# Fused two-layer block, scan stage: expert sum one slot later, lane denominators in the logarithm, last lane's products split between two engines

## What was changed

The sum of block k-2, no longer that of block k-1, stands in VectorE's slot k, and it stands between the products and the scores. The denominators 1, 2, 3, 4 of the lanes go into the scale of the logarithm: ScalarE does four logarithms of 128x4 in place of one of 128x16, and GpSimd's multiplication by the inverse denominators is gone. In slots of even batches GpSimd does the last lane's products as before; in slots of odd batches VectorE does all four lanes.

```diff
-            def rms_factor(k, b):
-
-                pool.wait_ge(s("zrs_done"), k + 1)
-                g.tensor_tensor(z_r[:, b % 2], z_rs[:, b % 2], inv_lane[:], ALU.mult).then_inc(s("zr_done"), 1)
-
             def scale_z(k, b):
                 pool.wait_ge(s("zr_done"), k + 1)
+
+                pool.wait_ge(s("xtok_done"), B + k)
                 g.tensor_tensor(zn[:].rearrange("p j (l d) -> p j l d", l=LANES),
...
                 if before2:
-                    rms_factor(k - 2, (b - 2) % B)
                     scale_z(k - 2, (b - 2) % B)
                     new_state(k - 2, (b - 2) % B)
                 if ahead:
                     sum_inputs(k + 1, (b + 1) % B)
-                    last_product(k + 1, (b + 1) % B)
+                    if b % 2 == 1:
+                        last_product(k + 1, (b + 1) % B)
...
             def rsqrt(k, b):
                 act.wait_ge(s("zms_done"), k + 1)
-                a.activation(z_ln[:, b % 2], z_ms[:, b % 2], ACT.Ln, scale=1.0 / LD).then_inc(s("zln_done"), 1)
-                act.wait_ge(s("zln_done"), k + 1)
-                a.activation(z_rs[:, b % 2], z_ln[:, b % 2], ACT.Exp, scale=-0.5).then_inc(s("zrs_done"), 1)
+
+                for lane in range(LANES):
+                    a.activation(z_ln[:, b % 2, :, lane], z_ms[:, b % 2, :, lane], ACT.Ln,
+                                 scale=float((1 + lane) ** 2) / LD).then_inc(s("zln_done"), 1)
+                act.wait_ge(s("zln_done"), LANES * (k + 1))
+                a.activation(z_r[:, b % 2], z_ln[:, b % 2], ACT.Exp, scale=-0.5).then_inc(s("zr_done"), 1)
...
             def products(k, b):
 
+                lanes = LANES - 1 if b % 2 == 0 else LANES
                 dve.wait_ge(s("left_tok_cp"), k + 1)
                 left = bank[1][:].rearrange("p (j l d) -> p j l d", j=TB, l=LANES).unsqueeze(3)
-                right = x_tok[:, b].rearrange("p j (m d) -> p j m d", m=LANES)[:, :, 0:LANES - 1].unsqueeze(2)
-                tt(prod[:, b % 2, :, :, 0:LANES - 1], left.broadcast_to([P, TB, LANES, LANES - 1, LD]),
-                   right.broadcast_to([P, TB, LANES, LANES - 1, LD]), ALU.mult).then_inc(s("prod_done"), 1)
+                right = x_tok[:, b].rearrange("p j (m d) -> p j m d", m=LANES)[:, :, 0:lanes].unsqueeze(2)
+                tt(prod[:, b % 2, :, :, 0:lanes], left.broadcast_to([P, TB, LANES, lanes, LD]),
+                   right.broadcast_to([P, TB, LANES, lanes, LD]), ALU.mult).then_inc(s("prod_done"), 1)
 
             def scores(k, b):
                 dve.wait_ge(s("prod_done"), k + 1)
-                dve.wait_ge(s("last_prod"), k + 1)
+                if b % 2 == 0:
+                    dve.wait_ge(s("last_prod"), k // 2 + 1)
...
                 if this:
                     products(k, b)
+
+                if summed:
+                    expert_sum(*summed)
+                if this:
                     scores(k, b)
                     score_max(k, b)
                     softmax_shift(k, b)
-                if summed:
-                    expert_sum(*summed)
                 if this:
                     exp_sum(k, b)
                     mix_values(k, b)
...
-            for lev in range(LEVELS - 1):
-                for j in range(B):
-                    slot(lev * B + (j + 1), (j + 1) % B, summed=(lev, j))
+            for n in range(1, E1 * B + 1):
+                slot(n, n % B, summed=divmod(n - 2, B) if n >= 2 else None)
             for k in range(1, B):
-                slot((LEVELS - 1) * B + k, k)
+                slot((LEVELS - 1) * B + k, k, summed=(E1 - 1, B - 1) if k == 1 else None)
```

More of the change, by code:

```diff
@@ L122, in build @@
         ones = sb("ones", [P, P])
-        inv_lane = sb("inv_lane", [P, TB, LANES])
         x = sb("x", [P, NT, P])
@@ L246, in build @@
         z_ln = sb("z_ln", [P, 2, TB, LANES])
-        z_rs = sb("z_rs", [P, 2, TB, LANES])
         z_r = sb("z_r", [P, 2, TB, LANES])
@@ L279, in build @@
             "left_tok_cp sum_done prod_done last_prod score_done smax_done ssub_done sexp_done ssum_done v_mm "
-            "mix_done mix2_done z_done zsq_done zms_done zln_done zrs_done "
+            "mix_done mix2_done z_done zsq_done zms_done zln_done "
             "zr_done zn_done xtok_done ffn_up ffn_relu ffn_down ffn_gated ffn_acc qT_mm v1_mm "
@@ L288, in build @@
         LD_ATTN, LD_L1 = 16 * 3, 16 * 5
-        IDENT_READY, CONSTS = 3, 10
+        IDENT_READY, CONSTS = 3, 6
         @block.sync
@@ L360, in _ @@
             g.tensor_copy(ident_bf[:], ident[:]).then_inc(cdone, 1)
-            for lane in range(LANES):
-                g.memset(inv_lane[:, :, lane:lane + 1], 1.0 / (1 + lane)).then_inc(cdone, 1)
             sel = s("sel_done")
```

## The computation

```python
def _combine(left, right, W):              # LANES = 4, hd = 32
    q = left.reshape(B, T, LANES, hd)
    k = right.reshape(B, T, LANES, hd)
    v = ((left + right) @ W).reshape(B, T, LANES, hd)
    scores = jnp.einsum('btld,btmd->btlm', q, k) * hd ** (-0.5)
    att = jax.nn.softmax(scores, axis=-1)
    z = jnp.einsum('btlm,btmd->btld', att, v)
    denom = (1.0 + jnp.arange(LANES, dtype=z.dtype))[None, None, :, None]
    z = _rms_norm(z) / denom               # z * rsqrt(mean(z*z) + 1e-8)
    return left + z.reshape(B, T, C)
...
    h = relu(einsum('nd,edh->neh', x_flat, w1) + b1)    # 8 experts, 128 -> 512
    y = einsum('neh,eho->neo', h, w2) + b2              # 512 -> 128
    out_flat = einsum('ne,neo->no', dense_gate, y)
```

## The kernel as it stood

| what | before |
|---|---|
| median of 3 (lowest to highest) | 697.52 us (691.24 to 699.67) |
| profiled execution, time / span | 689.52 us / 687.8 us |
| busy share: PE, DVE, ACT, POOL | 82%, 69%, 42%, 56% |
| first and last mix (L1464) start | 260.9 us, 667.8 us |
| one Ln or Exp of 128x16 on ACT (L1094, L1096) | 216 ns |
| copy of the sum's transpose on ACT (L1074) | 567 ns |
| square sum on DVE (L1453) | 696 ns |

### Its profile

One profiled execution on the slowest core, in us unless ns is written; L12 is line 12 of the kernel. 1 busy time (PEld: TensorE's weight loads), 2 busy tenths in 40 slices (PEclk: granted clock), 3 DMA queues, 4 the chain that ended last, 5 costly groups with the idle time before them and its releaser, 6 DMA issues.

```text
span 687.8 us, 8686 instructions
## 1 busy us (share of the span) xinstructions
PE 561.7 (82%) x2918; PEld 444.9 (65%) x2918; DVE 477.1 (69%) x857; ACT 287.0 (42%) x683; POOL 387.3 (56%) x366
## 2 busy tenths in 40 slices
PE   4979999999999968698686868788687786878665
PEld 4756566566666557587575757677576676757544
DVE  7567868768757558985767676765856756676795
ACT  3422422423422531564545454444534454454324
POOL 6910100310325633698677777677775776767784
PEclk9999999999999968899999999879979997897876
DMA  8320000000000010001101010111010010000102
GB/s 268 94 101 2 0 1 0 1 16 1 0 17 1 0 36 10 16 32 33 29 17 46 16 47 16 31 31 31 17 43 20 16 47 15 17 31 16 31 1 61
DMA packets 16600, 20.80 MB, mean 30 GB/s; under 512 B 2344, under 2 KB 10160, under 8 KB 16428
## 3 DMA queue, kind: packets, MB, share of 16 engines
q1 hardware_dynamic: 16556, 20.26, 9.9%
HBM read 9.76 MB, written 1.05 MB: 16 GB/s over the span
## 4 chain that ended last, share of the span: by engine, by line
PE 57%; DVE 22%; issue 10%; ACT 9%; POOL 1%; DMA 0%; ACTq 0%; DVEq 0%; POOLq 0%
PE bank L568 56%; DVE shared L1464 7%; ACT bank L1110 4%; DVE z_ms L1453 3%; ACT shared L1074 3%; PE bank L571 2%; DVE bank L1439 1%; ACT z_ln L1094 1%; DVE ssum L1457 1%; DVE shared L1298 1%; DVE shared L1433 1%; DVE shared L1303 1%; DVE shared L1221 1%; DVE shared L1409 0%; DMA x<-in_x 0%
## 5 line engine op out<-in xcount | busy, mean ns | idle before, releaser
L568 PE MATMUL bank<-w,shared 128*128 128x128 f32 x1024 | 150.3, 316 | 0.2
L568 PEld LDWEIGHTS bank<-w,shared 128*128 128x128 f32 x1024 | 145.8, 231 | 4.7 <-ACT shared L1101 4.6
L506 POOL TENSOR_TENSOR shared<-shared 128x1024 f32<-128x1024 f32 x36 | 85.0, 2361 | 110.2 <-DVE shared L1464 110.2
L568 PE MATMUL bank<-xnT_lo,wgu_hi 128*128 128x512 f32 x264 | 121.2, 459 | 9.6 <-ACT shared L1101 7.8
L568 PE MATMUL bank<-polar_x,shared 128*128 128x128 f32 x288 | 52.9, 340 | 79.1 <-ACT shared L1074 78.7
L568 PE MATMUL bank<-xnT_hi,wgu_lo 128*128 128x512 f32 x264 | 105.7, 400 | 0.0
L568 PEld LDWEIGHTS bank<-polar_x,shared 128*128 128x128 f32 x288 | 44.7, 237 | 94.1 <-ACT shared L1074 94.1
L568 PE MATMUL bank<-xnT_hi,wgu_hi 128*128 128x512 f32 x264 | 105.0, 398 | 0.0
L1473 DVE TENSOR_TENSOR shared<-shared,bank 128x512 f32<-128x512 f32 x28 | 19.3, 688 | 110.7 <-ACT bank L1110 110.7
L568 PE MATMUL bank<-shared 128*128 128x512 f32 (+3 forms) x280 | 89.6, 440 | 2.0 <-ACT shared L952 1.2
L1464 DVE TENSOR_TENSOR shared<-shared,bank 128x2048 f32<-128x2048 f32 x36 | 82.0, 2278 | 4.7 <-PE bank L568 4.7
(11 more groups left out here) (177 smaller groups left out, 826.0 us busy)
## 6 DMA issues: line engine op xcount, KB each, us to landing
w<-in_w SPq DMA_DIRECT2D x8, 256.0 KB, 3.1
shared<-in_w SPq DMA_DIRECT2D x1, 2048.0 KB, 8.8
left_tok<-state_ext SPq DMA_DIRECT2D x16, 128.0 KB
left_tok<-state_ext SPq DMA_DIRECT2D x8, 192.0 KB
shared<-in_wd SPq DMA_DIRECT2D x1, 1088.0 KB, 12.6
x<-in_x SPq DMA_DIRECT2D x4, 256.0 KB, 3.7
out<-x SPq DMA_DIRECT2D x4, 256.0 KB, 2.3
left_tok<-state_ext SPq DMA_DIRECT2D x4, 254.0 KB
```

Of the source, the lines that this page charges most:

```text
L506: g.tensor_tensor(mix2[:, b % 2].rearrange("p j l m d -> p (j l) (m d)"), mix[:, b % 2, :, :, 0:2].rearrange("p j l m d -> p (j l) (m d)") ...
L568: return nc.tensor.matmul(out, lhsT, rhs, start=start, stop=stop)
```

## Measured

The edit saved 14.2% of the run time.

| what | before | after |
|---|---|---|
| median (lowest to highest) | 696.17 us (691.24 to 699.67) | 596.59 us (595.56 to 598.67) |
| ratio, 95% interval | | 0.8578, 0.8518 to 0.8637 |
| profiled execution, time / span | 689.52 / 687.8 us | 598.67 / 597.0 us |
| mean distance of mixes, slots 5 to 32 | 12.06 us | 8.60 us |
| last mix's start to the end of the span | 20.0 us | 19.8 us |

The ratios compare fast runs: those more than 1.5% above the fastest of their kernel are left out of them.

A forecast was written before the change was run, and what follows sets the result against it. A ring of waits bounded the kernel at 12.0 us a slot; opened, the TensorE-ScalarE loop rules, 8.9 us at full clock, 9.8 to 10 us with both clocks. Over 31 slots about 64 us less: 633 us, range 612 to 656 us.

The forecast's parts named there:

- one ring of waits sets the pace: Scan slots of 12.0 us: four-step ring, VectorE idle 3.9 us a slot before the expert sum; summing a block gated earlier opens it.
- slots at the lower clock stay as they were: Scan after the change: slots at both clocks as before, so 9.8 to 10 us a slot instead of 12.0 us.
- its other side: TensorE in the scan: shorter gaps speak for a clock that holds and a gain of up to 85 us.
- 31 slots gain: Scan: the shorter slot counts over 31 slots, about 64 us in all.
- the loop of TensorE and ScalarE: Scan slot: down product, gatings, relus, small activations, copy, value product; 8.9 us at full clock, the loop that rules.
- VectorE's own loop: Scan slot: VectorE's work, part of the extra products and the uncovered exponential; 8.75 us.
- GpSimd has room: GpSimd in the scan: loses work through the change and has room; no size given.
- the down product might be held up by a sum behind four lanes of products: TensorE's down product, every second slot: waits for that sum, giving a smaller gain; no size given.
- the end without experts gains nothing: End of the kernel, without experts: no gain from the change.

## Looking back

### Why the prediction was right in kind and too small

**Main cause.** The kernel is 14% faster (696.2 to 596.6 us) because VectorE no longer waits, in every slot (one combine step of the scan), for the expert block that TensorE and ScalarE are just finishing. With the later sum and its new place alone the kernel took 601.2 us: 95 of the 100 us. The gain has two parts. The shorter rings, loops of engines that wait for one another, take a slot from 10.9 us at full clock to 8.6 us, some 2.3 us. The denser TensorE holds its full clock, which takes away the other 1.16 us of the old mean of 12.06 us.

**That one ring of waits sets the pace, and the sum opens it: right.** VectorE's wait before the expert sum was 98.1 us in 300 us and is gone. With the other two parts of the change but the old sum the kernel took 693.3 us, next to nothing. The old kernel shows it by itself, too. VectorE sums nothing for the first expert (`if e > 0` in `expert_sum`), and the slots before the first sum are 7.9 to 8.3 us apart; the first wait for ScalarE makes 13.3 us of the next. Two mixes (L1464) and the first expert sum (L1473) of the old kernel; the next mix starts at 315.83 us:

```profile
294.24 2.28 DVE L1464 TENSOR_TENSOR shared<-shared,bank 128x2048 f32<-128x2048 f32 x1
...
302.51 2.28 DVE L1464 TENSOR_TENSOR shared<-shared,bank 128x2048 f32<-128x2048 f32 x1
...
315.09 0.69 DVE L1473 TENSOR_TENSOR shared<-shared,bank 128x512 f32<-128x512 f32 x1 [4.73 <-ACT bank L1110]
```

**That slots at the lower clock stay as they were: wrong, and this is the step that failed.** The forecast took a loop of 8.9 us at full clock and raised it to 9.8 to 10 us "with slots at both clocks as before". The granted clock of TensorE between 310 and 550 us was 0.90 before and is 1.00 after. The cost of this step is about 1 us in each of 28 slots, some 28 of the 36 us that were missing. That the clock depends on the gap is shown: the old kernel with nine extra matmuls in each gap of 2.7 us took 666.4 us, 30 us less, with every slot at 10.90 us. The records of the old kernel show how it falls. In the gap below, TensorE has nothing to do from 444.8 us until the value product starts at 447.57 us, and that product then runs at half clock. Each row gives us, the busy time of PE, PEld, DVE, ACT and POOL, then clock, DMA share and GB/s.

```profile
443.00:446.00 3.00, 1.84 (x11) 1.23 (x8) 3.00 (x4) 1.07 (x2) 0.00 (x0) 1.00 0.00 0
446.00:449.00 3.00, 1.43 (x6) 1.43 (x7) 2.97 (x3) 2.39 (x6) 2.91 (x2) 0.64 0.00 0
449.00:452.00 3.00, 3.00 (x17) 3.00 (x15) 1.99 (x3) 1.05 (x4) 2.84 (x4) 0.50 0.00 0
```

0.50 is 1.2 GHz. It falls on the value and down products, which lie in the ring, so the slot pays for it: in the slot of 12.52 us the down product took 5.47 us and not 3.84, which is the 1.6 us that the slot was longer than 10.90 us. The Trainium skill, in "TensorE: Matmul & The Clock Gate", section "What's actually happening", says that "the default state is throttled, and activity releases the throttle"; the run with the extra matmuls agrees, 0.90 without them and 1.00 with them. The forecast named this as its other side, "a clock that holds and a gain of up to 85 us", but gave it no weight in the time. The 85 us do not follow from its own terms either: 12.0 us less 8.9 us in 31 slots is 96 us, close to the 100 us measured.

**That 31 slots gain: three too many.** The wait stands only where VectorE sums, in 28 slots. In the profiled executions these 28 slots gave 98.2 us, 3.5 us each; before them 4.2 us were lost and behind them 3.4 us. The three slots added some 6 us to the gain that was forecast, and so hid a part of what the clock left out.

**That the loop of TensorE and ScalarE takes 8.9 us and rules: 0.3 us too long, and not the one that rules.** It measures 8.56 us. The five small activations take 0.69 us and not 0.85, and gating with two relus 2.15 us and not 2.4, since each starts before the one ahead has ended; adding up the durations of the groups (1.12 and 1.29 us here) counts that overlap twice. VectorE's own loop was put at 8.75 us and measures 8.60 us, and the chain of waits lies on it. The two rings are within 0.04 us of each other, so shortening one alone could give hardly more than that in a slot; this is an estimate, no run tried it. The roots still stand ahead of the copy on ScalarE, in order: in one slot TensorE had written the copy's input by 448.6 us, and the copy started at 449.69 us, right behind the exponential of the roots. The Trainium skill says in the same page, section "Architectural detail: the array is 16× 32×32, not 1× 128×128", that ScalarE and VectorE are strict FIFO; the trace agrees with this start at 449.69 us.

**That GpSimd has room: right only thanks to the smaller parts of the change.** It is busy 91% of the slots now. With the sum moved alone its seven operations filled 8.85 us and set the pace; the lane denominators in the logarithm and the split of the last products are worth the 5 us from 601.2 to 596.6 us (no run of one kernel reaches into the runs of the other), and next to nothing without the later sum.

**That the down product might be held up by a sum behind four lanes of products: did not happen.** In such a slot the expert sum ended at 450.0 us and the down product started at 451.48 us. With the sum one slot later but behind the scores it did happen: TensorE waited 0.9 us in every second slot, and the kernel took 608.6 us. The place between products and scores is worth 12 us.

**That the end without experts gains nothing: right.** The last three distances between mixes grew from 26.3 to 29.8 us, and the time from the last mix to the end stayed at 20 us.

Not tried: a kernel with the new order and a forced lower clock. The clock's share is measured on the old order only, and the 2.3 us of the shorter rings is the difference of two full-clock slots, 10.90 us in the old kernel with the extra matmuls and 8.60 us in the new one.

### What to carry to other kernels

Where an engine sums up what two other engines are just producing, let it sum the product of one round earlier, and place that sum so that it ends before the producer's next write needs it; here the lag was worth most of the 100 us and the place 12 us. When a change closes a gap of TensorE in a loop, price the new loop at full clock, and price the old one from its full-clock slots, so that waits and clock are two terms of the sum. Count only the slots in which the wait really stands. Having found the new ring, add up the engines beside it as well: here VectorE's loop took 8.60 us, that of TensorE and ScalarE 8.56 us, and GpSimd, with all its old work, 8.85 us, and the small parts of the change only paid because of that.

### What was not expected of the hardware

With idle gaps of 2.7 us, one in each slot, TensorE's clock fell to 0.50 again and again: 18 of the 27 slots between the mixes of slots 5 and 32 took more than 10.9 us. With gaps of 0.3 us in the new kernel, or of 0.6 to 0.7 us in the old one with extra matmuls, it stayed at 1.00 for 240 us. Extra matmuls that feed nothing made the kernel 30 us faster. And four logarithms of 128x4 took 0.54 us in all, though each took 0.24 us by itself: small activations overlap. One logarithm of 128x16 took 0.22 us, so the split cost 0.3 us.
